# Norm products kept in PSUM, one expert moved from DMA scatter to an fp32 TensorE scatter, and zero products in TensorE's gaps

### What does this kernel compute?

```python
# layer 0: norm of h1; layer 2: rmsnorm before attention and MLP, then scale and shift
h2 = _sln(h1, w, ln_g, ln_b, Wg, bg, Wb, bb)            # layer 0
return h2 + h1
...
h = modulate(rmsnorm(x, g2, D), scale_mlp, shift_mlp)   # layer 2
h = jax.nn.gelu(h @ Wfc1.T + bfc1, approximate=True)
x = x + gate_mlp[:, None, :] * (h @ Wfc2.T + bfc2)
...
# layer 3: each of 8 experts takes its 128 best tokens
gate = jax.nn.softmax(tok @ Wgate.T, axis=-1)
vals, idx = jax.lax.top_k(gate.T, k_cap)
g = _ln(tok[idx_flat], mlp_g, mlp_b).reshape(k_cap, E, d)
y = jax.nn.gelu(jnp.einsum('ked,ehd->keh', g, fc1s) + b1s, approximate=True)
y = (jnp.einsum('keh,edh->ked', y, fc2s) + b2s) * w[..., None]
tok = tok.at[idx_flat].add(y.reshape(-1, d))
```

### What was edited?

The products of the norms (`modulate`, the layer-0 norm, the two residual gates of layer 2) are written to the PSUM bank that held the mean or the product, and not to SBUF; ScalarE forms the reciprocal root in that bank. Five experts and no longer six are added by DMA; expert 5 joins the one-hot products, which now take one fp32 product instead of three bf16 ones, so GpSimd's splitting goes. The two sums are read back in the other order and summed by halves. The numbers of zero products in the search and around the first experts change.

```diff
-ED = 6
+ED = 5
...
-            for i, (sum_, home) in enumerate(zip(sums, (XT, X2))):
-                sp.wait_ge(sem(f"added{i}"), 16 * (ED // 2))
+            for i, home in ((1, X2), (0, XT)):
+                sp.wait_ge(sem(f"added{i}"), 16 * ((ED + 1 - i) // 2))
...
-            for e in range(ED, E):
-                split_rows(e)
...
             pe.wait_ge(sem("cb"), 3)
+            keep_busy(6, 7)
             for i in range(DIG):
                 pe.wait_ge(sem("pred"), i + 1)
                 mm(PS[:, 3, 0:1], CB[:, 2 * P:3 * P], PRED[:, 0:1], start=True, stop=True).then_inc(sem("digit"), 1)
-                if i >= 3:
-                    keep_busy(4, 7)
+                keep_busy(7 if i + 1 < DIG else 6, 7)
...
-            keep_busy(3, 7)
+            keep_busy(5, 7)
             pe.wait_ge(sem("slots"), 1)
...
-            keep_busy(4, 7)
+            keep_busy(6, 7)
...
             def scatter(e):
-                pe.wait_ge(sem("ys"), e - ED + 1)
+                pe.wait_ge(sem("yw"), e + 1)
...
                 for t in range(NT):
-                    for w in range(3):
-                        m = mm(PS[:, 6 + t // 4, (t % 4) * P:(t % 4 + 1) * P], OTB[:, e, t, :], YS[:, w, e, :],
-                               start=(e == ED and w == 0 and t % 4 == 0), stop=(e == E - 1 and w == 2),
-                               skip_group_check=True)
+                    m = mm(PS[:, 6 + t // 4, (t % 4) * P:(t % 4 + 1) * P], OTF[:, e - ED, t, :], YR[:, e, :],
+                           start=(e == ED and t % 4 == 0), stop=(e == E - 1), skip_group_check=True)
...
             for e in range(AHEAD - 1):
                 slot_rows(e)
-                keep_busy(2, 7)
+                keep_busy(3, 7)
             turn_rows(0)
             for s in range(E + 2):
                 if s < E:
                     expert1(s)
+                if s < 2:
+                    keep_busy(2, 7)
...
             def norm_rs(k, hf):
                 if k in (2, 3):
                     act.wait_ge(sem(f"meansq{hf}"), k + 1)
-                    A(half(RS, hf), ms_bank(k, hf), ACT.Relu, bias=below[D]).then_inc(sem(f"floored{hf}"), 1)
-                    rsqrt(half(RS, hf), half(RS, hf), f"floored{hf}", k - 1, LN_SCALE, scaled_floor[D], half_ln, f"rstd{hf}", k + 1)
+                    ms = ms_bank(k, hf)
+                    A(ms, ms, ACT.Relu, bias=below[D]).then_inc(sem(f"floored{hf}"), 1)
+                    rsqrt(ms, ms, f"floored{hf}", k - 1, LN_SCALE, scaled_floor[D], half_ln, f"rstd{hf}", k + 1)
+                elif k == 1:
+                    rsqrt(ms_bank(k, hf), ms_bank(k, hf), f"meansq{hf}", k + 1, 1.0, eps, zero, f"rstd{hf}", k + 1)
...
             def modulate(k, hf, shift_):

                 dve.wait_ge(sem(f"rstd{hf}"), k + 1)
-                then(TT(half(HN, hf), half(HN, hf), half(RS, hf), ALU.mult))
-                TT(bview(half(HN, hf)), bview(half(HN, hf)), bb(ADA6[:, shift_, :], hf), ALU.add).then_inc(sem(f"hn{hf}"), 1)
+                ms = ms_bank(k, hf)
+                then(TT(ms, ms, half(HN, hf), ALU.mult))
+                TT(bview(half(HN, hf)), bview(ms), bb(ADA6[:, shift_, :], hf), ALU.add).then_inc(sem(f"hn{hf}"), 1)
...
-                    then(TT(half(T_, hf), half(T_, hf), half(RS, hf), ALU.mult))
+                    ms = ms_bank(1, hf)
+                    then(TT(ms, ms, half(T_, hf), ALU.mult))
                     dve.wait_ge(sem("h1_shift"), hf + 1)
-                    TT(half(XB, hf), half(HN, hf), half(T_, hf), ALU.add).then_inc(sem("x_done"), 1)
+                    TT(half(XB, hf), ms, half(HN, hf), ALU.add).then_inc(sem("x_done"), 1)
...
-                    then(STT(bview(half(T_, hf)), bview(p), BP[:, 1:2], bb(ADA6[:, 2, :], hf), ALU.add, ALU.mult))
-                    TT(half(XB, hf), half(XA, hf), half(T_, hf), ALU.add).then_inc(sem("h1"), 1)
+                    then(STT(bview(p), bview(p), BP[:, 1:2], bb(ADA6[:, 2, :], hf), ALU.add, ALU.mult))
+                    TT(half(XB, hf), p, half(XA, hf), ALU.add).then_inc(sem("h1"), 1)
...
                     gate = GV[:, e:e + 1]
-                    if e >= ED:
-                        TS(YS[:, 0, e, :], YF[:, e, :], gate, None, ALU.mult).then_inc(sem("yw"), 1)
                     TS(YR[:, e, :], YF[:, e, :], gate, None, ALU.mult).then_inc(sem("yw"), 1)
-            dve.wait_ge(sem("sums_back"), 64)
-            then(TT(XT, XT, X2, ALU.add))
+            for k in range(2):
+                dve.wait_ge(sem(f"sums_back{k}"), 32)
+                then(TT(XT[:, k * TH:(k + 1) * TH, :], XT[:, k * TH:(k + 1) * TH, :], X2[:, k * TH:(k + 1) * TH, :], ALU.add))
```

More of the change, by code:

```diff
@@ L173, in build @@
         OHB = AR1[:, 0:4 * TOK].bitcast(BF16).rearrange("p (t e n) -> p t e n", t=NT, e=E)
-        OTB = AR2[:, 0:4 * TOK].bitcast(BF16).rearrange("p (e t n) -> p e t n", e=E, t=NT)
+        OTF = AR2[:, 0:(E - ED) * TOK].rearrange("p (e t n) -> p e t n", e=E - ED, t=NT)
         ROW = AR1[:, 5 * TOK:5 * TOK + NT * E * RW // 2].bitcast(BF16).rearrange("p (t e w) -> p t e w", t=NT, e=E)
@@ L183, in build @@
         sums = (out, acc)
-        YS = AR2[:, 4 * TOK:4 * TOK + 3 * TOK // 2].bitcast(BF16).rearrange("p (w e n) -> p w e n", w=3, e=E)
         YF = RS.rearrange("p (e n) -> p e n", e=E)
@@ L290, in _ @@
                              XN[:, k * TH:(k + 1) * TH, :]).then_inc(sem("xn_stored"), 16)
-            for i, (sum_, home) in enumerate(zip(sums, (XT, X2))):
-                sp.wait_ge(sem(f"added{i}"), 16 * (ED // 2))
+            for i, home in ((1, X2), (0, XT)):
+                sp.wait_ge(sem(f"added{i}"), 16 * ((ED + 1 - i) // 2))
                 for k in range(2):
                     sp.dma_start(home[:, k * TH:(k + 1) * TH, :],
-                                 sum_[k * HALF:(k + 1) * HALF, :].rearrange("(t p) d -> p t d", p=P)).then_inc(sem("sums_back"), 16)
+                                 sums[i][k * HALF:(k + 1) * HALF, :].rearrange("(t p) d -> p t d", p=P)).then_inc(sem(f"sums_back{k}"), 16)
             for t in range(0, NT, 2):
@@ L382, in add_rows @@
                                      compute_op=ALU.add).then_inc(sem(f"added{e % 2}"), 16)
[L384 to L391, removed]
             pool.wait_ge(sem("xn_stored"), 32)
@@ L1251, in _ @@
                     act.wait_ge(sem("ot_ps"), e + 2 - ED)
-                    A(OTB[:, e + 1, :, :].rearrange("p t n -> p (t n)"), PS[:, 1, :].bitcast(BF16),
+                    A(OTF[:, e + 1 - ED, :, :].rearrange("p t n -> p (t n)"), PS[:, 1, :].bitcast(BF16),
                       ACT.Identity).then_inc(sem("ot"), 1)
@@ L1408, in tail2 @@
                     dve.wait_ge(sem("fc2_ps"), hf + 1)
-                    then(STT(bview(half(T_, hf)), bview(p), vcol("l2_bfc2"), bb(ADA6[:, 5, :], hf), ALU.add, ALU.mult))
-                    TT(half(XB, hf), half(XB, hf), half(T_, hf), ALU.add).then_inc(sem("x_done"), 1)
+                    then(STT(bview(p), bview(p), vcol("l2_bfc2"), bb(ADA6[:, 5, :], hf), ALU.add, ALU.mult))
+                    TT(half(XB, hf), p, half(XB, hf), ALU.add).then_inc(sem("x_done"), 1)
                 elif j == 6:
```

### What did one profiled run look like?

One profiled execution on the slowest core, in us unless ns is written; L12 is line 12 of the kernel. 1 busy time (PEld: TensorE's weight loads), 2 busy tenths in 40 slices (PEclk: granted clock), 3 DMA queues, 4 the chain that ended last, 5 costly groups with the idle time before them and its releaser, 6 DMA issues.

```text
span 305.7 us, 7585 instructions
## 1 busy us (share of the span) xinstructions
PE 248.9 (81%) x3246; PEld 140.2 (46%) x3251; DVE 224.9 (74%) x435; ACT 165.7 (54%) x265; POOL 66.1 (22%) x75
## 2 busy tenths in 40 slices
PE   8967988967762987899989999999968716769981
PEld 3513443322330324456545765757645401249871
DVE  0788899678877378985499788887866688767743
ACT  2793458778674545787496675765831250013530
POOL 7085230146009100000000000000010100057870
PEclk9998999989785799999999999999989966776999
DMA  7996000000000000000052000000000020010354
GB/s 258 428 427 228 2 3 2 1 0 2 0 2 0 0 2 3 0 2 2 2 208 80 10 3 11 2 11 13 1 14 10 9 69 0 0 36 19 44 94 140
DMA packets 10161, 16.36 MB, mean 53 GB/s; under 512 B 1424, under 2 KB 8720, under 8 KB 9488
## 3 DMA queue, kind: packets, MB, share of 16 engines
q1 hardware_dynamic: 8288, 14.35, 12.8%
q0 software_dynamic: 1120, 0.92, 2.0%
q10 hardware_dynamic: 720, 0.60, 0.6%
HBM read 13.38 MB, written 2.49 MB: 52 GB/s over the span
## 4 chain that ended last, share of the span: by engine, by line
PE 55%; DVE 28%; ACT 8%; issue 4%; DMA 2%; POOL 1%; SPq 0%; DVEq 0%; POOLq 0%
PE PS L707 5%; PE PS L654 4%; PE PS L642 4%; PE PS L627 4%; PE PS L697 4%; DVE PTB L1666 3%; PE PS L681 3%; PE PS L663 3%; PE PS L412 3%; PE PS L909 3%; PE PS L572 3%; PE PS L579 2%; PE PS L918 2%; DVE AR L1698 2%; ACT WK L968 1%
## 5 line engine op out<-in xcount | busy, mean ns | idle before, releaser
L327 POOL TENSOR_TENSOR AR<-WK,CO 128x1024 f32<-128x1024 f32 x16 | 32.5, 2043 | 50.3 <-DVE WK L1394 24.2
L412 PE MATMUL PS<-IDLE 128*128 128x512 bf16 x78 | 26.3, 466 | 2.1 <-POOL EPSC L306 1.3
L354 POOL MEMSET AR<- 128x8 bf16 x8 | 1.0, 125 | 115.2 <-ACT AR L1100 115.2
L1100 ACT ACTIVATE AR<-PS,V 128x512 f32<-128x512 f32 x32 | 22.7, 770 | 3.9 <-PE PS L663 3.9
L1444 DVE TENSOR_TENSOR AR<-PS,ST 128x1024 f32<-128x1024 f32 x16 | 19.4, 1222 | 6.2 <-ACT ST L968 6.2
L1239 ACT ACTIVATE OA<-PS,V 128x128 f32<-128x128 f32 x8 | 3.7, 457 | 33.8 <-PE PS L900 33.8
L480 PE MATMUL PS<-AR,QT 64*32 64x256 f32 x256 | 12.0, 433 | 7.3 <-DVE EX L1335 4.9
L663 PE MATMUL PS<-CO,AR 128*128 128x128 f32 x128 | 17.1, 277 | 0.9 <-DVE AR L1444 0.9
L654 PE MATMUL PS<-W3S,WK 128*128 128x512 f32 x32 | 17.3, 629 | 0.0
L663 PEld LDWEIGHTS PS<-CO,AR 128*128 128x128 f32 x128 | 14.1, 141 | 6.7 <-DVE AR L1444 6.3
L707 PE MATMUL PS<-OA,W3S 128*128 128x128 f32 x128 | 16.1, 279 | 1.2 <-issue 1.2
(11 more groups left out here) (290 smaller groups left out, 581.8 us busy)
## 6 DMA issues: line engine op xcount, KB each, us to landing
W3S<-in_w SPq DMA_DIRECT2D x1, 2180.0 KB, 16.1
W<-in_w SPq DMA_DIRECT2D x1, 2048.0 KB, 10.6
FC<-in_wm SPq DMA_DIRECT2D x1, 2048.0 KB, 19.2
W<-in_wm SPq DMA_DIRECT2D x1, 2048.0 KB, 7.5
W<-in_w SPq DMA_DIRECT2D x1, 1152.0 KB, 7.3
XA<-in_xT SPq DMA_DIRECT2D x2, 256.0 KB, 4.1
B<-in_b2s SPq DMA_DIRECT2D x1, 512.0 KB, 19.4
odd_sum<-IDLE SPq DMA_DIRECT2D x4, 128.0 KB, 18.6
```

What stands on the lines that cost most here:

```text
L327: nc.gpsimd.tensor_tensor(KBD[:, n % 2, :, :], SQ[:, c:c + P].unsqueeze(1).broadcast_to([P, HR, P]), hmask.unsqueeze(2).broadcast_to([P, H ...
L412: mm(bank(b_), IDLE[:, 0:P], IDLE[:, :], start=True, stop=True)
L1100: A(QK3[:, t % 2, s, 4 * k:4 * k + 4, :].rearrange("p c n -> p (c n)"), bank((k3_bank(t) if s else q3_bank(t)) + k), ACT.Identity, bias=vc ...
```

### How fast was the old version?

| what | value |
|---|---|
| time, median of 3 runs | 308.27 us (307.62 to 309.87) |
| time of the profiled execution | 307.63 us |
| span of the profiled execution | 305.7 us |
| busy share PE, DVE, ACT, POOL | 81%, 74%, 54%, 22% |
| mean granted TensorE clock | 0.915 |
| granted clock, slices 30 to 39 of 0 to 39, in tenths | 9 9 6 6 7 7 6 9 9 9 |
| chain that ended last, by engine | PE 55%, DVE 28%, ACT 8% |
| L412, the zero products | 78, mean 466 ns |
| L327, masked keys on POOL | 16, mean 2043 ns |
| L1335, DVE 128x512 reading PSUM, 70 to 170 us | 8, mean 692 ns |

### What happened to the run time?

The kernel now needs 2.9% less time.

The kernel after takes 299.96 us (median of 4 runs, 299.56 to 300.47) beside 309.07 us before (307.62 to 309.91): ratio 0.9711, 95% interval 0.9664 to 0.9758, so 2.9% faster. The runs of one kernel spread by some us; ratios are taken over undisturbed runs only, medians over all. The profiled execution of after took 299.56 us with a span of 297.6 us; that of before had 305.7 us. The difference of the spans is 8.1 us.

What follows compares the result with a forecast made beforehand. The chain of waits was taken to run through a layer-2 norm, the stretch from digit search to experts, and the end; 2.5 + 2.7 + 2.1 = 7.3 us less gave 301 us, range 297 to 306.

Steps and rivals of the forecast that it cites:

- the term for the search: Eight digit products of the digit search: filled TensorE gaps hold the clock, 0.5 us less.
- The norm of layer 2: Two VectorE operations of one half: with the product in PSUM up to 3.2 us less, about 2.5 reaching the end.
- The danger that the forecast saw there: Digit search: clock falls anyway, seven slow fills overrun each gap by 1.2 us, ending near 310 us; slower by over 1%: 0.06.
- The first experts: First three experts after the search: filled gaps hold TensorE's clock, about 2.2 us less after new fill and row fetches.
- The forecast's loss of 3.7 us: First three experts: some 3.7 us lost to TensorE running slowly, before subtracting 0.9 us of new fill and row-fetch delays.
- The end: Read-back of the two sums: without the sixth scatter the later read falls away, 2.1 us less; added fp32 product fits.

### Why was the prediction right?

The time fell from 309.07 to 299.96 us, with 301 us forecast in a range of 297 to 306. No single part carries the outcome. Its cause is three waits that went, of about the same size: VectorE's wait for GpSimd in a norm of layer 2, the first experts at half of TensorE's clock, and the sixth scatter at the end. Each part was put in alone: the norms took 2.4 us off (1.1 to 3.8), the zero products 3.5 us (from 8.0 less to 1.0 more, so unclear by the time alone; 2.0 us in the traces), the scatter 2.3 us (0.8 to 3.7).

Between the two profiled executions the stages shrank by 3.8 us up to the search, 0.3 us from there to the first expert product, 2.4 us to the fifth scatter and 1.6 us to the first output tile, which is the whole 8.1 us. In the mean over all eight traces, with and without each part, it is 3.5, 0.2, 1.8 and 2.5 us. Of the first number only 2.0 us is the norm; the rest is most likely a chance of the clock. So that 301 us was met to 1 us is partly luck: the term for the search came to nothing, and what the parts leave of the measured 2.9%, 8.9 us, some 2 us, is given to none of them.

**The norm of layer 2 (forecast 2.5 us).** Right in the mechanism. Two VectorE products with both inputs in SBUF waited for GpSimd, which was building masked keys from SBUF, and took 2.36 and 2.28 us; with one input in PSUM they take 0.70 and 0.69 us. A product of TensorE that forms the mean comes ahead of them, the first product of the MLP behind them. That the wait for GpSimd is the reason was shown without PSUM: with GpSimd's keys of one tile started later and all operands left in SBUF, the second product took 0.69 us and the first 1.44, and from the end of the mean product to the first MLP product it took 4.49 us, beside 6.96 in the kernel before and 4.30 in the kernel after. So PSUM itself adds some 0.2 us there (ScalarE's operations go from 0.72 to 0.66 us). The forecast took 0.7 us off the 3.2 us for other work behind the norm. The traces show that work: in the kernel after the two products are done in 1.42 us in place of 4.66, some 3.2 us less, but the first MLP product starts only 2.66 us sooner behind the mean product, because TensorE first waits for GpSimd's keys of one tile (done at 93.65 us) and then has 1.11 us of attention products to do. With the mean product at the same speed, 2.0 us are left at the start of the search. The difference of 3.8 us between the two first traces there holds 1.8 us that were there by the end of the mean product. It took 2.08 us in the kernel before and 1.13 in the kernel after, but 1.13 and 1.17 us in two other runs with the code of before up to there, so these 1.8 us are put down to chance; whether the change makes the fast case likelier stays open.

The Trainium skill, page "SBUF — State Buffer", section "Who interferes with whom", says that a VectorE instruction with two SBUF inputs contends with a GpSimd instruction that reads SBUF, and calls the port pair that the two share an exclusive lock. The trace agrees on both sides: 2.36 us for VectorE's product behind GpSimd, and 2.81 in place of 1.89 us for GpSimd's behind VectorE.

**The search (forecast 0.5 us).** This step failed. The forecast let the eight small products that sum the digit counts run faster at a higher clock. They take 0.18 to 0.20 us on the chain in both kernels, and a digit takes 2.27 to 2.28 us in both; the granted clock of the search rose from 0.65 to 1.00 for nothing. With the zero products inside the search put back as they were, the kernel took 299.68 us, beside 299.96. The danger that the forecast saw there, seven zero products at the low clock overrunning the gap of 2.10 us, did not come: they took 1.67 us, at a granted clock of 1.00.

**The first experts (forecast 2.2 us).** Right in kind: from the first expert product to the fifth scatter the four kernels with the new zero products behind the search took 17.35 us in the mean, the four without 19.18, so 1.8 us less, and another 0.2 us ahead of the first expert product. The forecast's loss of 3.7 us is there in the kernel before (products of 2.08, 2.08, 1.92 and 1.88 us where 1.06 do); a little less of it than forecast reached the fifth scatter. In the kernel before the granted clock fell to 0.50, the level of 1.2 GHz, between 270 and 271 us, about 1 us ahead of the first expert product, and stayed there until 281 us, with products of 2.08 us; in the kernel after it was 1.00, the level of 2.4 GHz, with products of 1.16 and 1.06 us. The search did not have to be filled: with the search itself left at a mean of 0.67, the new zero products behind it kept that stretch at 1.00 (0.92 before), and the first expert product took 1.16 us. Those between the first experts stayed in, too, so their share is not known.

**The end (forecast 2.1 us).** Right in kind: with six experts by DMA, the stage from the issue of the fifth scatter to the first output tile took 11.3 us in the mean of five traces, with five experts 8.9 us in three. The kernel after with the sixth scatter put back took 303.01 us in place of some 300, though GpSimd's splitting stayed out and the sum stayed halved. The forecast let the later of the two read-backs fall away. Both are still there; the other sum now goes first, and the last read-back starts 4.00 us after the fifth scatter's issue in place of 5.36. That is 1.4 us between the two first traces, and 1.6 us with what follows, beside the 2.1 us forecast. The size that it left out is the landing of the fifth scatter, 4.0 us after its issue where it took 3.25 us. That the read-back of the other sum beside it is the reason is not shown: the same landing took 5.0 us in a trace without it. The forecast had the added fp32 product fit beside the read-back, and it does, but only just: an fp32 scatter of one expert occupies TensorE for 1.9 us, and the last ends 0.68 us before the first output tile is added. A fourth such expert would overrun that, by this estimate.

### What carries over to other kernels?

When a VectorE product takes a multiple of what the same shape takes elsewhere in the trace, look at what GpSimd does in those microseconds, and give one of the two something else to read or another time to run. Before a burst of TensorE work that follows a quiet stage, fill the stretch right ahead of it first and measure whether the rest of the stage needs it: here the search, whose chain lies on VectorE, took 2.27 us per digit at either clock. Before a difference between two traces is put down to a change, look whether a product ahead of the change has the same length in both: here 1.8 of 3.8 us were there by the end of a product whose length differed between runs of the same code. In a chain of scatters through DRAM, the landing and the read-back of the last one stand at the end, here 3.49 and 3.03 us, and one scatter less brings both forward, here by 1.6 to 3 us.

### What did the runs show of the hardware?

- VectorE and GpSimd took turns by whole instructions: a GpSimd product that came 0.16 us after VectorE's ran 0.92 us longer (2.81 against 1.89 us), and a VectorE product of 0.69 us took 1.40 to 2.36 us and ended some 0.55 us behind GpSimd's instruction, so its length went by how much of that instruction was still to run.
- A search at a mean granted clock of 0.67 did not hurt the experts behind it: with the stretch between them filled, the clock stood at 1.00 there and in the experts.
- The landing of an indirect scatter with addition and the read-back behind it varied from trace to trace by more than some of the effects studied: 3.15 to 4.28 us for the landing of the last one, 3.03 to 4.60 us for the read-back of a sum.
